# Two sparse-mask products of a graph layer with the other operand held stationary

### What is the reference?

```python
h = jnp.maximum(_layernorm(x, axis=-1), 0.0)          # x: 4096 x 256, adj: 4096 x 4096 of 0 and 1
type_sum = adj @ h                                    # its dot with half of Wa and of Wb goes into the two gates
attn_a, attn_b = sigmoid([type_sum, h] @ Wa.T + ba), sigmoid([type_sum, h] @ Wb.T + bb)
hw = h @ W_sa
scores = (hw @ a_left)[:, None] + (hw @ a_right)[None, :]
e = where(adj != 0, exp(-leaky_relu(scores, 0.01)), 0.0)
x_a = (e / (sum(e, axis=1) + 1e-5)) @ hw
x_b = adj @ (h @ W_gcnb) + b_gcnb
out = x + sigmoid(attn_a * x_a + attn_b * x_b)
```

### What was edited?

- TensorE now holds a 128x128 piece of the normalised, rectified x and streams 512 columns of mask or g past it: 4 matmuls of mask and 6 of g a unit. The result is the sum over nodes, features by 512 output nodes.
- The weights are applied to those sums once a group: 4 row blocks, 6 matmuls of 258 columns for the mask's sums and 6 of 256 for g's. The sums are split into high and low parts for that by ScalarE and VectorE.
- There is no feature stage and no transpose. Normalisation is done in pairs of blocks inside the first group.
- GpSimd adds up g over the blocks for the denominator; four small matmuls with ones reduce it over partitions.
- The mask gets its type by a second DMA, from SBUF to SBUF.
- The exponential goes to PSUM (two buffers). g is split in pairs of units.
- The dot products of x with the attention and gate vectors are VectorE reductions. Groups 1 to 7 normalise their own four blocks once more for them.
- The two accumulators have one buffer each; mask units run 8 units ahead of g units.

The core of the diff; in VectorE's loop q counts pairs of units, p = q - 3 is the pair whose g is formed, jp its place in the group of 16 pairs:

```diff
 LN_EPS = 1e-5
 DEN_EPS = 1e-5
 Z_MIN = -88.0
-RING = 4
-
-
-def build(nc, x, adjt, weights, a_sa, biases, out):
+
+
+def build(nc, x, adjt, weights, wsat, a_cols, gate_rows, biases, out):
...
-    START = (0, 2)
-    AB = 8
-    XS = 4
-    TAIL = 1 + (NB - 1) // AB * AB
-    LEAD = 11
-    PLEAD = 16
-    assert NB % RING == 0 and NB >= PLEAD + RING and (NB - 1 - LEAD) % RING == 0 and D == 2 * P
-
...
+            def move_mask(p):
+                sp.wait_ge(adj_in[p % RAW], 16 * (p // RAW + 1))
+                if p >= MSK:
+                    sp.wait_ge(conv_done, 2 * (p - MSK) + 2)
+                    sp.wait_ge(stt_done, 2 * (p - MSK) + 2)
+                sp.dma_start(mask[:, p % MSK, :, :].bitcast(F32).rearrange("p s i -> p (s i)"),
+                             raw[:, p % RAW, :, :].rearrange("p s i -> p (s i)")).then_inc(mask_in[p % MSK], 16)
...
+            def to_esum(p):
+                g, jp = p // PG, p % PG
...
+                pool.wait_ge(stt_done, 2 * p + 2)
...
+                else:
+                    pool.wait_ge(esum_done, p)
+                    pool.tensor_tensor(s, s, src, ALU.add).then_inc(esum_done, 1)
+                if jp == PG - 1:
+                    pool.wait_ge(esum_done, p + 1)
+                    pool.tensor_tensor(esum[:, g % 2, 0, :], esum[:, g % 2, 0, :], esum[:, g % 2, 1, :], ALU.add).then_inc(merge_done, 1)
...
+                for b in (2 * q, 2 * q + 1):
+                    act.activation(xn[:, b % (2 * XN), :], xin[:, b % XS, :], ACT.Relu, bias=nmr[:, b:b + 1],
+                                   scale=rstd[:, b:b + 1]).then_inc(xn_done, 1)
+                act.wait_ge(xn_done, 2 * q + 2)
+                s = (2 * q) % (2 * XN)
+                act.activation(x_hi[:, 2 * q:2 * q + 2, :], xn[:, s:s + 2, :], ACT.Copy).then_inc(xhi_done, 1)
...
+            def to_exp(n):
+                g, j = n // NB, n % NB
+                if n >= 2:
+                    act.wait_ge(stt_done, n - 1)
...
+                act.activation(e_ps[:, n % 2, :], lbc[:, g % 2, :], ACT.Exp, bias=nr[:, j:j + 1],
+                               scale=-(1.0 - SLOPE)).then_inc(exp_done, 1)
+
+            def to_hi(p):
+                act.wait_ge(stt_done, 2 * p + 2)
+                if p >= RH:
+                    act.wait_ge(attn_done, 2 * (p - RH) + 2)
+                act.activation(g_hi[:, p % RH, :, :], g_all[:, p % RG, :, :], ACT.Copy).then_inc(ghi_done, 1)
...
+            def attn_hi(g):
+                for f in range(2):
+                    if f == 0:
+                        act.wait_ge(attn0_done, g + 1)
+                    else:
+                        act.wait_ge(attn_done, NB * (g + 1))
+                    if g and f == 0:
+                        act.wait_ge(post_mm, 2 * GB * g)
+                    act.activation(a_hi[:, f, :], attn_ps[:, f, :], ACT.Copy).then_inc(ahi_done, 1)
...
+            def to_g(n):
+                p, j = n // 2, n % NB
...
+                dve.wait_ge(mask_in[p % MSK], 16 * (p // MSK + 1))
+                if n < NB:
+                    dve.wait_ge(cap_done, j // 2 + 1)
+                if n % 2 == 0 and p >= RG:
+                    dve.wait_ge(esum_done, p - RG + 1)
+                    dve.wait_ge(ghi_done, p - RG + 1)
+                dve.scalar_tensor_tensor(out=g_all[:, p % RG, n % 2, :], in0=e_ps[:, n % 2, :], scalar=cap[:, j:j + 1],
+                                         in1=mask[:, p % MSK, n % 2, :].bitcast(F32), op0=ALU.min, op1=ALU.mult).then_inc(stt_done, 1)
+
+            def to_lo(p):
+                dve.wait_ge(ghi_done, p + 1)
+                dve.tensor_tensor(g_lo[:, p % RH, :, :], g_all[:, p % RG, :, :], g_hi[:, p % RH, :, :].bitcast(F32),
+                                  ALU.subtract).then_inc(glo_done, 1)
...
+                if q + 2 < LNP:
+                    stat(q + 2)
+                if q < LNP:
+                    rest_x(q)
...
+                    dots_r(q)
...
+                p = q - LAG
+                if 0 <= p < NPAIR:
+                    to_g(2 * p)
+                    to_g(2 * p + 1)
+                if 1 <= p <= NPAIR:
+                    to_lo(p - 1)
+                if not 0 <= p < NPAIR:
+                    continue
...
+                if jp == 13:
+                    conv_lo(g)
+                if g and jp == 1:
+                    attn_lo(g - 1)
...
+                if g and jp == 4:
+                    shares(g - 1)
+                if g and 4 <= jp < 8:
+                    mix(g - 1, jp - 4)
+                if g + 1 < NG and jp in (6, 7):
+                    if jp == 6:
+                        for k in range(GB):
+                            dve.wait_ge(xg_done, GB * g + k + 1)
+                            dots_l(g + 1, xg[:, k, :], k)
+                    for k in (2 * (jp - 6), 2 * (jp - 6) + 1):
+                        dots_gate(g + 1, xg[:, k, :], k)
...
+            def conv(c):
+                g, j, p = c // NB, c % NB, c // 2
+                pe.wait_ge(mask_in[p % MSK], 16 * (p // MSK + 1))
+                if g == 0:
+                    pe.wait_ge(xlo_done, j // 2 + 1)
+                m = mask[:, p % MSK, c % 2, :]
+                for f in range(2):
+                    cols = slice(f * P, (f + 1) * P)
...
+                    pe.matmul(conv_ps[:, f, :], x_hi[:, j, cols], m, start=(j == 0), stop=False)
+                    mm = pe.matmul(conv_ps[:, f, :], x_lo[:, j, cols], m, start=False, stop=(j == NB - 1))
...
+                mm.then_inc(conv_done, 1)
...
+            def attn(u):
+                g, j, p = u // NB, u % NB, u // 2
+                pe.wait_ge(glo_done, p + 1)
+                hi, lo = g_hi[:, p % RH, u % 2, :], g_lo[:, p % RH, u % 2, :]
+                for f in range(2):
+                    cols = slice(f * P, (f + 1) * P)
+                    if g and j == 0:
+                        pe.wait_ge(alo_done, 2 * (g - 1) + f + 1)
+                    pe.matmul(attn_ps[:, f, :], x_hi[:, j, cols], hi, start=(j == 0), stop=False)
+                    pe.matmul(attn_ps[:, f, :], x_lo[:, j, cols], hi, start=False, stop=False)
+                    mm = pe.matmul(attn_ps[:, f, :], x_hi[:, j, cols], lo, start=False, stop=(j == NB - 1))
...
+                mm.then_inc(attn_done, 1)
+
+            def times_w(out_cols, s_hi, s_lo, ib, cols):
+                rows = slice(ib * P, (ib + 1) * P)
+                parts = [(a, w, f) for f in range(2) for a, w in ((s_hi, w_hi), (s_hi, w_lo), (s_lo, w_hi))]
+                for i, (a, w, f) in enumerate(parts):
+                    mm = pe.matmul(out_cols, a[:, f, rows], w[:, f, cols], start=(i == 0), stop=(i == len(parts) - 1))
+                mm.then_inc(post_mm, 1)
...
+            def attn_rows(g, ib):
+                if ib < 2:
+                    pe.wait_ge(z_out, GB * g + ib + 3)
+                else:
+                    pe.wait_ge(y_done, GB * g + ib - 1)
+                if ib == 0:
+                    pe.wait_ge(merge_done, g + 1)
+                    pe.wait_ge(alo_done, 2 * g + 2)
+                    for k in range(GB):
+                        mm = pe.matmul(post_ps[:, 0, D + 2 * k:D + 2 * k + 2], esum[:, g % 2, 0, k * P:(k + 1) * P], ones[:, 0:2],
+                                       start=True, stop=True)
+                    mm.then_inc(den_mm, 1)
+                times_w(post_ps[:, ib % 2, 0:D], a_hi, a_lo, ib, slice(0, D))
+
+            pe.wait_ge(abc_done, 1)
...
+            for c in range(2 * LEAD):
+                conv(c)
...
+            for u in range(NU):
+                c = u + 2 * LEAD
+                if u and u % NB == 0 and c < NU:
+                    conv(c)
+                    conv(c + 1)
+                attn(u)
+                if c < NU and not (u >= NB and u % NB in (0, 1)):
+                    if c % NB == 1:
+                        conv(c - 1)
+                    if c % NB != 0:
+                        conv(c)
+                for g in range(NG):
+                    for ib in range(GB):
+                        if u == g * NB + 26 + (2 * ib if g < NG - 1 else ib):
+                            conv_rows(g, ib)
+                        if u == (g + 1) * NB + 4 + 2 * ib:
+                            attn_rows(g, ib)
+            for ib in range(GB):
+                attn_rows(NG - 1, ib)
 
 
```

More of the change, by code:

```diff
@@ L44, in build @@
     KC = D // P
-    WC = D + 4
-    FC = 2 + WC
-    MC = D + 2
-    START = (0, 2)
-    AB = 8
-    XS = 4
-    TAIL = 1 + (NB - 1) // AB * AB
-    LEAD = 11
-    PLEAD = 16
-    assert NB % RING == 0 and NB >= PLEAD + RING and (NB - 1 - LEAD) % RING == 0 and D == 2 * P
-    sl_dram = nc.dram_tensor("sl_scratch", [NB, P], F32, kind="Internal").ap()
+    NU = NG * NB
+    PG = NB // 2
+    NPAIR = NU // 2
+    WC = 2 * D + 2
+    LNP = NB // 2
+    LEAD = 4
+    LAG = 3
+    RAW = 3
+    MSK = 6
+    XS = 8
+    XN = 3
+    RG = 3
+    RH = 3
+    assert D == 2 * P and NB == 32 and NG == 8
```

(257 more changed lines are left out.)

761 lines of the change are left out of this document (269 added, 492 removed).

### What does the profiler show before the change?

The page is one execution under the profiler, slowest core; times in us unless marked ns, Lnnn a source line. Parts: engine busy times, 40 slices in busy tenths (PEclk is TensorE's granted clock), DMA queues, the critical chain, the costliest instruction groups (busy, mean ns, idle before and its releaser), DMA issues.

```text
span 715.5 us, 18755 instructions
## 1 busy us (share of the span) xinstructions
PE 678.9 (95%) x5568; PEld 675.5 (94%) x5568; DVE 482.5 (67%) x855; ACT 400.2 (56%) x702; POOL 225.4 (32%) x347
## 2 busy tenths in 40 slices
PE   4996959999999999999999999999999999999994
PEld 3996959999999999999999999999999999999994
DVE  5994625558765786559755876578655975587654
ACT  4885625546655655565555665566556555565543
POOL 3431112223432234223422343223422342234321
PEclk9998889999999999999999999999999999999998
DMA  6231453333343334332443334333433244333420
GB/s 198 76 122 24 15 106 117 111 109 117 118 151 128 117 104 160 130 111 96 141 151 105 116 117 152 127 117 109 154 129 119 89 147 146 107 114 118 160 75 29
DMA packets 37004, 82.87 MB, mean 116 GB/s; under 512 B 6912, under 2 KB 19328, under 8 KB 36992
## 3 DMA queue, kind: packets, MB, share of 16 engines
q1 hardware_dynamic: 36848, 82.21, 34.8%
q10 hardware_dynamic: 144, 0.53, 0.2%
HBM read 78.52 MB, written 4.21 MB: 116 GB/s over the span
## 4 chain that ended last, share of the span: by engine, by line
PE 90%; DMA 4%; issue 2%; DVE 1%; ACT 1%; POOL 1%; SPq 0%; ACTq 0%; POOLq 0%; DVEq 0%
PE acc L694 34%; PE acc L698 17%; PE acc L696 17%; PE acc L699 17%; PE pf L677 5%; DMA raw<-in_adjt 2%; DMA sl_scratch<-lr 1%; DMA a_bc<-in_a_sa 1%; PE pt L665 1%; ACT stage L385 0%; ACT stage L458 0%; DVE wprod L565 0%; POOL rstd L283 0%; POOL mask L273 0%; ACT xn L343 0%
## 5 line engine op out<-in xcount | busy, mean ns | idle before, releaser
L499 DVE SCALAR_TENSOR_TENSOR e<-e,cap,mask 128x512 f32<-128x512 f32 x256 | 200.0, 781 | 200.4 <-POOL mask L273 155.5
L273 POOL TENSOR_SCALAR mask<-raw 128x512 fp32r<-128x512 f32 x256 | 177.9, 696 | 438.6 <-PE acc L699 422.9
L371 ACT ACTIVATE g_hi<-e 128x512 fp32r<-128x512 f32 x256 | 161.6, 631 | 255.9 <-DVE e L499 245.0
L694 PE MATMUL acc<-feat_hi,mask 128*128 (+1 forms) x1024 | 291.7, 285 | 10.0 <-DVE g_lo L504 10.0
L698 PE MATMUL acc<-feat_lo,g_hi 128*128 (+1 forms) x1024 | 290.8, 284 | 0.0
L696 PE MATMUL acc<-feat_hi,g_hi 128*128 (+1 forms) x1024 | 290.3, 283 | 0.0
L694 PE MATMUL acc<-feat_lo,mask 128*128 (+1 forms) x1024 | 289.9, 283 | 0.0
L699 PE MATMUL acc<-feat_hi,g_lo 128*128 (+1 forms) x1024 | 289.3, 283 | 0.0
L694 PEld LDWEIGHTS acc<-feat_hi,mask 128*128 128x128 f32 x1024 | 195.0, 190 | 11.9 <-issue 11.6
L504 DVE TENSOR_TENSOR g_lo<-e,g_hi 128x512 fp32r<-128x512 f32 x256 | 197.8, 773 | 0.1
L694 PEld LDWEIGHTS acc<-feat_lo,mask 128*128 128x128 f32 x1024 | 195.2, 191 | 0.0
(11 more groups left out here) (55 smaller groups left out, 263.4 us busy)
## 6 DMA issues: line engine op xcount, KB each, us to landing
raw<-in_adjt SPq DMA_DIRECT2D x128, 512.0 KB, 3.2
xin<-in_x SPq DMA_DIRECT2D x16, 256.0 KB, 2.7
xres<-in_x SPq DMA_DIRECT2D x8, 512.0 KB, 3.4
out<-xres SPq DMA_DIRECT2D x7, 512.0 KB, 3.0
lbc<-sl_scratch SPq DMA_DIRECT2D x8, 256.0 KB, 3.5
wraw<-in_weights ACTq DMA_DIRECT2D x1, 520.0 KB, 3.8
out<-xres SPq DMA_DIRECT2D x4, 128.0 KB, 1.8
a_bc<-in_a_sa SPq DMA_DIRECT2D x1, 256.0 KB, 5.7
```

Source lines behind the costliest of these rows:

```text
L273: pool.tensor_scalar(mask[:, s, :], raw[:, s, :], 1.0, 0.0, ALU.mult, ALU.add).then_inc(mask_done, 1)
L371: act.activation(g_hi[:, s, :], e[:, s, :], ACT.Copy).then_inc(ghi_done, 1)
L499: dve.scalar_tensor_tensor(out=e[:, s, :], in0=e[:, s, :], scalar=cap[:, bass.ds(j, 1)], in1=mask[:, s, :].bitcast(F32), op0=ALU.min, op1= ...
L694: mm = pe.matmul(acc[:, ib, 1, 0:MC], mask[:, s, cols], feat(f, 1, 2, 2 + MC), start=(first and i == 0), stop=(last and i == 1))
```

### How fast was the old version?

| | before |
|---|---|
| time, median of 3 runs (lowest to highest) | 717.53 us (716.92 to 718.49) |
| span of the profiled execution | 715.5 us |
| TensorE (PE) busy | 678.9 us, 95% |
| VectorE (DVE) busy | 482.5 us, 67% |
| ScalarE (ACT) busy | 400.2 us, 56% |
| GpSimd (POOL) busy | 225.4 us, 32% |
| DMA moved | 82.87 MB, mean 116 GB/s |

### What was expected?

VectorE was to bound the first group and TensorE the seven later ones: 10 us start, 112, seven groups at 80 and 12 of end make 694 us, a little contention 697, between 660 and 740; faster 0.66.

### What happened to the run time?

New time over old: 0.987, so faster.

The changed kernel takes 708.2 us (median of 4 runs, 707.58 to 711.07) against 718.01 us before in the same comparison. The ratio is 0.987, with a 95% interval of 0.9856 to 0.9884: faster by 1.3%.

What follows compares the result with a forecast made beforehand.

Steps and rivals of the forecast that it cites:

- The wide matmul: TensorE in the units: one matmul of 512 columns takes about 0.226 us, all 2,560 take 579 us instead of 618.
- TensorE at 78 us a group, 80 with waits: Each group: TensorE needs about 78 us including short weight matmuls; 2 us of waits added, seven groups at 80.
- the single accumulators at the group borders: At group borders single accumulators make TensorE wait; part of the estimated 2 us of waits a group.
- VectorE being late in the pairs with dots: In pairs of units with dot products VectorE is late for TensorE; part of the estimated 2 us a group.
- VectorE at 112 us in the first group: First group: normalisation and first dots join VectorE's work, which takes some 112 us while TensorE waits.
- the contention: GpSimd adding 1,024 columns a pair beside VectorE makes 694 us 697; strongest way to slower, about 750 us, slower 0.30.
- The end: After the last group: 12 us of end, with that group itself counted at 80 us like the others.
- The mask by DMA: Moving the mask to DMA should not bind, since the DMA share before was 0.36.

### Why was the prediction right in direction and too high in gain?

The forecast was 697 us, a gain of 20.5 us; measured were 708.2 us and 9.8 us. The time lies in the range given (660 to 740).

The main cause of the outcome: the wide matmuls and the dropped feature stage do save TensorE's time, and GpSimd's addition of g, put beside VectorE, takes 29.4 us of the saving back. With 16 of the addition's 1,024 columns left, which leaves the softmax's denominators incomplete, the kernel took 678.8 us, 38 us less than the kernel before (716.9 us beside it); with the whole addition it took 708.2 us. The forecast without its 3 us for contention was 694 us, so its other terms were together 15 us too dear, and it is luck that this hid half of the 29.4 us.

- *The wide matmul* was estimated at 0.226 us for 512 columns, 579 us in all. It measured 0.2275 us and 582 us. Issued as two halves of 256 columns the kernel took 723.5 us, so the width alone is worth 15.3 us here. By count the halves should cost about 28 us in the seven later groups; the difference fell into time in which TensorE had been waiting (a later group needs 4.0 us more and took 1.8 us more).
- *TensorE at 78 us a group, 80 with waits*: the matmuls need 79.5 us, and a group took 81.7 us. The 1.7 us above the forecast make about 10 us over six groups. The forecast put its 2 us of waits down to the single accumulators at the group borders and to VectorE being late in the pairs with dots. The borders were not the cause: with the addition cut short a group took 79.5 us and TensorE did not wait, with accumulators and dots unchanged. The pairs with dots were the right place, but only because the dots are held there: one of them took 2.25 us beside an addition instead of 0.42, and TensorE then waited 1.02 us.
- *VectorE at 112 us in the first group* was the wrong mechanism. The forecast had VectorE's own work set the group, and the group end at 122 us; it ended at 131.3 us. With the addition cut short in the first group alone, that group fell from 99.7 to 83.0 us and the kernel to 692.0 us, with all of VectorE's work in place; the group then ended at 114.1 us. So the forecast without the hold was 8 us too dear and the hold of 17 us was left out, and part of the one error covered the other. Two things made VectorE's work too dear: the listed durations overlap at their ends (a cap, the instruction that caps and masks the exponential, lists 0.74 us and the next one starts 0.66 us later), and the 1,024-column split of g was taken as two of 0.77 us, where it takes 1.13 us from start to start. Unheld, VectorE needs about 4.7 us for a pair of units (caps 1.32, splits of g and x 1.13 and 0.67, dots 0.69, statistics 0.88), TensorE 4.55 us.
- *The step that failed is the contention*. The forecast named it as the strongest way to slower, with the right engine to suspect, and then put 3 us for it into the sum. It cost 29.4 us, 16.2 of them in the first group. It thought of VectorE as slower by a share; the runs show the two engines taking turns. An instruction of VectorE with two tensors in SBUF and GpSimd's addition do not run at the same time, so caps 1.32, split of g 1.13, addition about 2.3, what is left of the split of x 0.5 and dots 0.7 stand in one row, 5.95 us, and that is the measured distance of two pairs in the first group. The addition itself was read too short as well: the 1.9 us is the mean of a row of two shapes, and with 1,024 columns the kernel before shows 2,225 ns:

```profile
L316 POOL TENSOR_TENSOR xres<-stage,xres 128x1024 f32<-128x1024 f32 x7 | 15.6, 2225 | 1.2 <-POOL stage L312 1.2
```

- *The end* was priced at 80 us for the last group and 12 us after it; together they took 84.2 us, 8 us less, because the masks run eight units ahead, so that 32 wide matmuls of the last group (7.3 us) lie in the group before it. That hid part of the miss.
- *The mask by DMA* was expected not to bind, and alone it did not: TensorE waited 8.2 us in all for masks, 5.6 us of it before the first matmul of g and 2.6 us in the six middle groups. With the addition cut short, the same DMA caused no wait in those groups.

The Trainium skill, page "SBUF — State Buffer", section "Who interferes with whom", says that VectorE's second SBUF port is shared with GpSimd under an exclusive lock, and that a VectorE instruction with two SBUF inputs and a GpSimd instruction that reads SBUF block one another for a whole instruction, while one with a single SBUF input is not touched unless it runs in a mode that takes both ports. This case agrees: the split of x took 1,926 ns beside additions and 667 ns without them, the cap with one input in PSUM took 741 ns in both.

### What carries over to other kernels?

Before work is moved to GpSimd, list which VectorE instructions of the same stretch read two tensors from SBUF, and add their time and GpSimd's as if one engine did both; here instructions with one of two operands in PSUM did not count (741 ns with and without the addition). Cutting the GpSimd instruction into pieces moves the wait to the next instruction and does not shorten the sum: with the addition in four pieces the first group took 99.3 us instead of 99.7. Where TensorE waits for such a row, a cheaper matmul is worth less than its count says: here the narrow matmuls, about 28 us dearer by count (2,240 in the later seven groups at 0.0125 us), cost 15.3 us only, because TensorE had been waiting.

### What did the runs show of the hardware that was not expected?

- The hold works both ways: a GpSimd addition of 16 columns took 1.13 us while VectorE split 1,024 columns (1.13 us from start to start) and 0.22 us at the shortest, and GpSimd's addition of 1,024 columns took 3.3 us, of which about 2.3 us came after VectorE's split had ended.
- Tiny VectorE instructions are held as well. In the groups of the changed kernel from 294.5 to 375.8 us (line, engine, operation, shapes, count | busy us, mean ns | idle), adding 1 to a tile of 8 columns took 2.36 us and adding a constant to one of 4 columns 2.19 us, where in the kernel before the same steps took 172 and 169 ns. Each ended as a GpSimd addition ended (303.17 after 303.14 us, 309.33 after 309.30 us), and with the addition cut short in all groups the first took 186 ns in the mean. These two read only one tensor from SBUF, so the rule of two tensors does not name every instruction that is held.

```profile
L541 DVE TENSOR_SCALAR ez<-ez 128x8 f32<-128x8 f32 x1 | 2.4, 2359 | 0.0
L558 DVE TENSOR_SCALAR dn<-dn 128x4 f32<-128x4 f32 x1 | 2.2, 2185 | 0.0
```

- A matmul of 512 columns with its own weight load started every 0.2275 us at a granted clock of 1.00, the 2.4 GHz level. The Trainium skill, page "TensorE: Matmul & The Clock Gate", section "Back-to-back issue gap", gives about 131 ns for a sustained stream with 512 columns; this trace, whose operands are fp32r, does not agree.
- DMA moved 221 GB/s at a share of 0.69 in the six middle groups, with masks written from SBUF to SBUF, and 110 GB/s at 0.30 in the last. VectorE instructions that GpSimd does not hold took the same in both (cap 741 ns, bias add 422 and 417 ns).
